# Handing a split adjacency to TensorE in halves of 1024 columns, and loading it in transfers of 512 KB

**Trace summary.** How to read it: one execution, slowest core, us unless ns; L and a number is a source line. 1 busy time by engine, 2 the same in 40 slices (tenths; PEclk the granted TensorE clock), 3 DMA queues, 4 the chain that set the end, 5 groups by cost and what they waited for, 6 DMA issues and landing times.

```text
span 1132.0 us, 12069 instructions
## 1 busy us (share of the span) xinstructions
PE 1044.4 (92%) x4592; PEld 833.7 (74%) x4592; DVE 821.9 (73%) x825; ACT 682.7 (60%) x806; POOL 73.8 (7%) x46
## 2 busy tenths in 40 slices
PE   1589997989999899999999899999999999999996
PEld 1478875878787777677767688777888788887885
DVE  6577876997565878644669787857648774488996
ACT  2787578544345675645467677757537763477773
POOL 0102032010010100001010100101000100001000
PEclk9999999999999999999999999999999999999999
DMA  9999998756455777634556799868858885599984
GB/s 385 422 422 419 421 411 334 281 202 237 173 186 181 270 299 278 235 138 160 188 205 256 287 364 348 324 239 294 333 177 336 317 345 185 186 330 322 356 308 169
DMA packets 44984, 320.40 MB, mean 283 GB/s; under 512 B 5120, under 2 KB 5376, under 8 KB 6528
## 3 DMA queue, kind: packets, MB, share of 16 engines
q1 hardware_dynamic: 44928, 319.64, 75.3%
HBM read 317.53 MB, written 2.10 MB: 282 GB/s over the span
## 4 chain that ended last, share of the span: by engine, by line
PE 34%; issue 14%; DVE 7%; ACT 5%; DMA 5%; POOL 2%; POOLq 0%; DVEq 0%; ACTq 0%
PE acc L1147 19%; PE acc L1171 10%; DVE a_low L1011 4%; ACT a_high L712 4%; DMA raw<-a_rows 3%; POOL rstd L563 2%; DMA raw<-a_cols 1%; PE E L1074 1%; PE E L1097 1%; PE E L1094 1%; ACT work L590 1%; DVE stats L730 1%; PE E L1101 1%; PE E L1100 1%; DVE mv L736 0%
## 5 line engine op out<-in xcount | busy, mean ns | idle before, releaser
L1011 DVE TENSOR_TENSOR a_low<-raw,a_high 128x2048 fp32r<-128x2048 f32 x250 | 569.6, 2289 | 223.1 <-ACT a_high L712 130.0
L712 ACT CAST a_high<-raw 128x2048 fp32r<-128x2048 f32 x186 | 353.3, 1909 | 191.1 <-PE acc L1171 116.3
L1147 PE MATMUL acc<-a_high,h_high 128*128 128x512 f32 x1280 | 409.5, 401 | 41.3 <-DVE h_low L892 18.3
L1147 PE MATMUL acc<-a_high,h_low 128*128 128x512 f32 x1280 | 399.7, 394 | 0.0
L1171 PE MATMUL acc<-a_low,h_high 128*128 128x512 f32 x1280 | 340.0, 395 | 15.0 <-DVE a_low L1011 14.7
L1147 PEld LDWEIGHTS acc<-a_high,h_high 128*128 128x128 f32 x1280 | 239.1, 190 | 102.5 <-issue 41.6
L1171 PEld LDWEIGHTS acc<-a_low,h_high 128*128 128x128 f32 x1280 | 240.1, 189 | 75.7 <-DVE a_low L1011 26.1
L1147 PEld LDWEIGHTS acc<-a_high,h_low 128*128 128x128 f32 x1280 | 243.4, 190 | 52.4
L707 ACT ACTIVATE a_high<-raw 128x1024 fp32r<-128x1024 f32 x128 | 134.2, 1051 | 85.0 <-PE acc L1171 83.3
L563 POOL TENSOR_TENSOR rstd<-veps,mhalf 128x8 f32<-128x8 f32 x12 | 39.7, 3310 | 791.2 <-DVE veps L739 791.2
L590 ACT ACTIVATE work<-x,shift,rstd 128x128 f32<-128x128 f32 x64 | 26.0, 482 | 26.1 <-DVE shift L752 26.1
(11 more groups left out here) (106 smaller groups left out, 503.3 us busy)
## 6 DMA issues: line engine op xcount, KB each, us to landing
raw<-a_rows SPq DMA_DIRECT2D x186, 1024.0 KB, 5.5
raw<-a_cols SPq DMA_DIRECT2D x89, 1024.0 KB, 5.6
held<-a_rows SPq DMA_DIRECT2D x14, 1024.0 KB, 12.8
held<-a_cols SPq DMA_DIRECT2D x11, 1024.0 KB, 12.4
x<-x_in SPq DMA_DIRECT2D x4, 512.0 KB, 11.8
out<-x SPq DMA_DIRECT2D x4, 512.0 KB, 7.9
par<-params SPq DMA_DIRECT2D x1, 707.5 KB, 14.6
brow<-rows SPq DMA_DIRECT2D x2, 64.0 KB, 12.4
```

The lines of the kernel that those rows point to most:

```text
L712: nc.scalar.copy(a_high[:, s % SPLIT, :], landed_in(unit)).then_inc(act_unit, 1)
L1011: nc.vector.tensor_tensor(a_low[:, s % SPLIT, :], new, a_high[:, s % SPLIT, :].bitcast(F32), ALU.subtract).then_inc(dve_unit, 1)
L1147: nc.tensor.matmul(acc[:, r.bank, bass.ts(c, BANK)], part[:, b, :], a_high[:, slot, column(jb, c)], start=unit == r.first and jb == 0 and ...
```

**Old kernel.**

| what | value |
|---|---|
| median of three runs | 1132.6 us |
| profiled execution, its own time | 1133.95 us |
| span of its profile | 1132.0 us |
| TensorE matmul, busy | 1044.4 us (92%) |
| VectorE, busy | 821.9 us (73%) |
| ScalarE, busy | 682.7 us (60%) |
| GpSimd, busy | 73.8 us (7%) |
| moved by DMA | 320.40 MB, mean 283 GB/s |

**Reference program.**

```python
def reference(x, adj, ...):
    h = jnp.maximum(_layernorm(x), 0.0)
    x = x + L0(h, adj)      # (d^-1/2 (A+I) d^-1/2) @ h @ W.T + b, d = row sums of A+I
    h = jnp.maximum(_layernorm(x), 0.0)
    x = x + L1(h, adj)      # relu((adj @ h) @ W_msg.T + b_msg), then a GRU cell
    h = jnp.maximum(_layernorm(x), 0.0)
    x = x + L2(h, adj)      # (A / row sums) @ h @ W_in + (A.T / column sums) @ h @ W_out
    h = jnp.maximum(_layernorm(x), 0.0)
    x = x + L3(h, adj)      # relu(inv_deg * (alpha A + (1-alpha) I) @ h @ W.T + b)
    return x
```

**Change tried.** The split buffers become rings of 6 halves of 1024 columns each (the same memory as 3 units). A half of `a_high` is counted when ScalarE has rounded it, when VectorE has subtracted it, and when TensorE has done its multiplications with it (`pe_high`, new); ScalarE writes a half again once TensorE's `a_high` products and VectorE are through with it, and no longer waits for the `a_low` products of the unit. A half of `a_low` has its own count (`pe_half`). So ScalarE and VectorE issue two operations of 1024 columns where they issued one of 2048 (ScalarE already issued two where it sums columns), and TensorE waits for each half. Each unit is loaded with two transfers of 512 KB, each with its own count and each released by VectorE's half of the earlier unit in that buffer. The list of visits is written in another form, with the same visits in the same order; the constants of the schedule keep their values.

```diff
-SPLIT = 3
+HIGH, LOW = 6, 6
...
-        a_high = sb("a_high", [P, SPLIT, JB * GC], F32R)
-        a_low = sb("a_low", [P, SPLIT, JB * GC], F32R)
+        a_high = sb("a_high", [P, HIGH, GC], F32R)
+        a_low = sb("a_low", [P, LOW, GC], F32R)
...
-        landed = [sem(f"landed{i}") for i in range(RAW + HELD)]
+        landed = [[sem(f"landed{i}_{jb}") for jb in range(JB)] for i in range(RAW + HELD)]
...
-                if old is not None:
-                    if LOADS[old][3]:
-                        sp.wait_ge(dve_unit, SPLIT_NO[old] + 1)
...
-                sp.dma_start(landed_in(unit), source).then_inc(landed[SLOT[unit]], 16)
+                for jb in range(JB):
+                    if old is not None and LOADS[old][3]:
+                        sp.wait_ge(dve_half, JB * SPLIT_NO[old] + jb + 1)
...
+                    mine = bass.ts(jb, GC)
+                    sp.dma_start(landed_in(unit)[:, mine], source[:, mine]).then_inc(landed[SLOT[unit]][jb], 16)
...
-                act.wait_ge(landed[SLOT[unit]], 16 * landings(unit))
-                wait(act, pe_unit, s - SPLIT + 1)
...
-                    nc.scalar.copy(a_high[:, s % SPLIT, :], landed_in(unit)).then_inc(act_unit, 1)
+                for jb in range(JB):
+                    h = JB * s + jb
+                    act.wait_ge(landed[SLOT[unit]][jb], 16 * landings(unit))
+                    wait(act, pe_high, h - HIGH + 1)
+                    wait(act, dve_half, h - HIGH + 1)
+                    target, source = a_high[:, h % HIGH, :], landed_in(unit)[:, bass.ts(jb, GC)]
...
+                        nc.scalar.copy(target, source).then_inc(act_half, 1)
...
-                    dve.wait_ge(act_unit, s + 1)
-                    wait(dve, pe_unit, s - SPLIT + 1)
-                    nc.vector.tensor_tensor(a_low[:, s % SPLIT, :], new, a_high[:, s % SPLIT, :].bitcast(F32),
-                                            ALU.subtract).then_inc(dve_unit, 1)
+                    for jb in range(JB):
+                        h = JB * s + jb
+                        dve.wait_ge(act_half, h + 1)
+                        wait(dve, pe_half, h - LOW + 1)
+                        nc.vector.tensor_tensor(a_low[:, h % LOW, :], new[:, bass.ts(jb, GC)],
+                                                a_high[:, h % HIGH, :].bitcast(F32), ALU.subtract).then_inc(dve_half, 1)
...
-                pe.wait_ge(act_unit, s + 1)
...
+                for jb in range(JB):
+                    b = j * GB + k * JB + jb
+                    pe.wait_ge(act_half, JB * s + jb + 1)
+                    for r in mine:
+                        for part in (h_high[LAYER[r.p] % 2], h_low[LAYER[r.p] % 2]):
...
+                    last.then_inc(pe_high, 1)
+                for jb in range(JB):
+                    b = j * GB + k * JB + jb
+                    pe.wait_ge(dve_half, JB * s + jb + 1)
...
-                last.then_inc(pe_unit, 1)
+                    last.then_inc(pe_half, 1)
```

More of the change, by code:

```diff
@@ L3 @@
 from contextlib import ExitStack
+import itertools
 N = 4096
@@ L59, in sweep @@
     return out
+PASSES = [[(2, 2, [0]), (3, 3, [0]), (2, 3, [0]), (1, 1, [0]), (1, 3, [0, 1]), (1, 2, [0, 1]), (0, 3, [0, 1]), (0, 2, [0, 1]), (0, 1, [0, 1])], [(3, 2, [1]), (2, 1, [1]), (0, 0, [1]), (2, 3, [1]), (1, 1, [1]), (1, 0, [1]), (2, 2, [1]), (2, 0, [1, 2]), (3, 0, [1, 2]), (3, 3, [1]), (3, 1, [1, 2])], [(3, 0, [3]), (3, 1, [3]), (3, 2, [3]), (2, 0, [3]), (2, 1, [3]), (3, 3, [3]), (2, 2, [3]), (3, 2, [2]), (3, 3, [2]), (2, 3, [3]), (2, 1, [2]), (2, 2, [2]), (2, 3, [2, 4]), (1, 0, [3]), (1, 1, [3]), (1, 2, [3]), (1, 3, [3]), (1, 3, [2, 4]), (1, 2, [2, 4]), (1, 0, [2]), (1, 1, [2]), (0, 0, [3]), (0, 1, [3]), (0, 2, [3]), (0, 3, [3]), (0, 3, [2, 4]), (0, 2, [2, 4]), (0, 1, [2, 4]), (0, 0, [2])], [(3, 3, [4]), (3, 2, [4]), (3, 1, [4]), (1, 1, [4]), (3, 0, [4]), (1, 0, [4]), (0, 0, [4]), (2, 1, [4]), (2, 2, [4]), (2, 0, [4])]]
@@ L62, in visits @@
 def visits():
[L65 to L80, removed]
@@ L82, in visits @@
-    out += [(g, j, [L3], "") for g, j in ((3, 3), (3, 2), (3, 1), (1, 1), (3, 0), (1, 0), (0, 0),
-                                          (2, 1), (2, 2), (2, 0))]
+    out, seen = [], set()
+    for g, j, products in itertools.chain(*PASSES):
+        first = products != [L2T] and (g, j) not in seen
+        if first:
+            seen.add((g, j))
+        out.append((g, j, products, "cols" if first else ""))
     return out
@@ L147, in same_kind_before @@
     return sum(load[4] == LOADS[unit][4] for load in LOADS[:unit])
-PASS_ENDS = [SWEEP] + [SWEEP + VU * visits for visits in (9, 20, len(VISITS) - 10, len(VISITS))]
+PASS_ENDS = [SWEEP + VU * sum(len(p) for p in PASSES[:n]) for n in range(len(PASSES) + 1)]
 SAVED_AFTER = {(L1, 3, 2)}
@@ L180, in runs @@
         r.has_partial = r.final and len(same) > 1
+        assert len(same) <= 2
     freed = [-1, -1]
@@ L193 @@
 RUNS = runs()
-TURN_AT, PROJECT_AT = {L0: -1, L1: 1, L3: -1}, {L0: 3, L2: 2, L2T: 2, L3: 3}
-MSG_AT, GATES_AT, MIX_AT = 2, (4, 6), 11
-TAKE_AT, SCALE_AT, HIGH_AT = 2, {L2: 5, L2T: 5, L3: 6}, {L0: 7, L1: 16, L2: 12}
-ACT_NORM_AT = {L1: (16, 16), L2: (10, 11)}
-ACT_MSG_AT, ACT_GATES_AT, ACT_NEW_AT = 4, (6, 9), (7, 10)
-OWN_AT, ADD_OWN_AT = {L0: -2, L1: 1, L3: -2}, (3, 1)
-RESIDUAL_AT = {L0: 5, L1: 13, L2: 6, L2T: 6, L3: 7}
-STATS_AT, NORM_AT, LOW_AT = {L0: (5, 5), L1: (13, 14), L2: (7, 8)}, {L0: 6, L1: 15, L2: 9}, {L0: 8, L1: 17, L2: 13}
-DVE_NEW_AT, DVE_MIX_AT = (6, 9), (8, 11)
+TURN_AT = {L0: -1, L1: 1, L3: -1}
+PROJECT_AT = {L0: 3, L2: 2, L2T: 2, L3: 3}
+MSG_AT = 2
+GATES_AT = (4, 6)
+MIX_AT = 11
+TAKE_AT = 2
+TAKE_LATER = {}
+SCALE_AT = {L2: 5, L2T: 5, L3: 6}
+HIGH_AT = {L0: 7, L1: 16, L2: 12}
+ACT_NORM_AT = {L1: (16, 16), L2: (10, 11)}
+ACT_MSG_AT = 4
+ACT_GATES_AT = (6, 9)
+ACT_NEW_AT = (7, 10)
+OWN_AT = {L0: -2, L1: 1, L3: -2}
+ADD_OWN_AT = (3, 1)
+RESIDUAL_AT = {L0: 5, L1: 13, L2: 6, L2T: 6, L3: 7}
+STATS_AT = {L0: (5, 5), L1: (13, 14), L2: (7, 8)}
+NORM_AT = {L0: 6, L1: 15, L2: 9}
+LOW_AT = {L0: 8, L1: 17, L2: 13}
+DVE_NEW_AT = (6, 9)
+DVE_MIX_AT = (8, 11)
+DEGREES_AT = 22
 ROW_STATS_AT = (-1, 2, 0, -3)
@@ L287, in take_unit @@
 def take_unit(r):
-    return (r.epilogue.start if r.final and r.p != L1 else r.closed) + TAKE_AT
+    start = r.epilogue.start if r.final and r.p != L1 else r.closed
+    return start + TAKE_AT + TAKE_LATER.get((r.p, r.g, r.final), 0)
 ACT_TAKES, DVE_TAKES = takes(False), takes(True)
@@ L419, in build_gnn @@
         rounded = sem("rounded")
-        landed = [sem(f"landed{i}") for i in range(RAW + HELD)]
-        act_unit = sem("act_unit")
-        dve_unit = sem("dve_unit")
-        pe_unit = sem("pe_unit")
+        landed = [[sem(f"landed{i}_{jb}") for jb in range(JB)] for i in range(RAW + HELD)]
+        act_half = sem("act_half")
+        dve_half = sem("dve_half")
+        pe_high = sem("pe_high")
+        pe_half = sem("pe_half")
         act_take = sem("act_take")
@@ L526, in _ @@
                 old = last_use_before(unit)
-                if old is not None:
-                    if LOADS[old][3]:
-                        sp.wait_ge(dve_unit, SPLIT_NO[old] + 1)
-                    elif LOADS[old][4] == SUMS_ON["S"]:
+                for jb in range(JB):
+                    if old is not None and LOADS[old][3]:
+                        sp.wait_ge(dve_half, JB * SPLIT_NO[old] + jb + 1)
+                    elif old is not None and LOADS[old][4] == SUMS_ON["S"]:
                         sp.wait_ge(act_summed, same_kind_before(old) + 1)
-                    else:
+                    elif old is not None:
                         sp.wait_ge(dve_summed, same_kind_before(old) + 1)
-                if SLOT[unit] >= RAW:
-                    assert unit < SWEEP
-                sp.dma_start(landed_in(unit), source).then_inc(landed[SLOT[unit]], 16)
+                    mine = bass.ts(jb, GC)
+                    sp.dma_start(landed_in(unit)[:, mine], source[:, mine]).then_inc(landed[SLOT[unit]][jb], 16)
                 if n in X_AFTER:
@@ L614, in take @@
             def take(r):
-                act.wait_ge(pe_unit, splits_before(r.closed))
+                act.wait_ge(pe_half, JB * splits_before(r.closed))
                 if r.final and r.p != L1:
@@ L700, in _ @@
                 s = SPLIT_NO[unit]
-                act.wait_ge(landed[SLOT[unit]], 16 * landings(unit))
-                wait(act, pe_unit, s - SPLIT + 1)
-                if sums == "cols":
-                    for jb in range(JB):
-                        b = j * GB + k * JB + jb
[L707 to L711, removed]
-                    nc.scalar.copy(a_high[:, s % SPLIT, :], landed_in(unit)).then_inc(act_unit, 1)
+                for jb in range(JB):
+                    h = JB * s + jb
+                    act.wait_ge(landed[SLOT[unit]][jb], 16 * landings(unit))
+                    wait(act, pe_high, h - HIGH + 1)
+                    wait(act, dve_half, h - HIGH + 1)
```

(63 more changed lines are left out.)

**Predicted.** The prediction took TensorE to bound most of the kernel, busy for 1044 of 1132 us. Its sum was 1132.6 - 25 (shorter waits) + 10 (added operations and waits), about 1118 us, with a range of 1102 to 1136 us.

**Outcome.** New time over old: 0.9858, so faster.

The changed kernel took 1116.28 us (median of four runs, 1115.26 to 1116.51) beside 1132.37 us for the kernel before on the same chip. The ratio is 0.9858, with a 95% interval of 0.9837 to 0.9880. The profiled execution has a span of 1114.6 us.

A forecast was written before the change was run, and what follows sets the result against it.

The forecast's parts named there:

- gross gain of 25 us: TensorE's waits for `a_low` (26.1 us) and `a_high` (11.6 us): at most 38 us to be had, two thirds counted.
- costs of 10 us: Added operations lengthen the chain by 4.5 us on ScalarE and 3.5 us on VectorE; twice the waits on TensorE add 2 us.
- The step that failed: At TensorE's waits: it starts 0.95 us earlier on late `a_high`, 1.1 us on late `a_low`; ScalarE runs further ahead.
- a term of the sum that was left at nothing: In the sweep, with DMA engines full at 420 GB/s, half-size transfers should move at nearly that rate; no time was counted.
- The rival: Sweep and last layer lose some 8 us each, only 10 us of stalls go: about 1148 us; chance of slower 0.20.
- the two stretches with little slack: Last layer (VectorE busy 90 of 100 us) and sweep (DMA full): added 0.19 us per unit and slower sweep in full.

**Why the prediction was right, and where it was not.**

**Direction, size and range were right, the size in part by luck.** The forecast was 1118 us from a gross gain of 25 us and costs of 10 us; measured were 1116.28 us beside 1132.37 us, ratio 0.9858 (0.9837 to 0.9880). The 25 us were two thirds of all waits of TensorE's weight loads for `a_low` and `a_high` (38 us). But the matmuls themselves were idle only 14.7 us ahead of `a_low` products, and most of the gain came from an overlap that the sum does not hold. Too large a price for the wrong steps stood in for the missing one.

**The main cause is the hand-over from ScalarE to VectorE in halves.** VectorE can subtract the first 1024 columns while ScalarE rounds the other 1024. With this hand-over alone in the kernel before, the time went from 1130.93 to 1112.54 us (ratio 0.9831, 0.9806 to 0.9856): it is enough. With this hand-over alone undone in the changed kernel, it went to 1137.56 us, above the 1130.93 of before (1.0052, 1.0033 to 1.0071): it is necessary. From the start of a unit's round to the end of its subtraction the median of all 264 units was 4.57 us before and 3.86 us with this hand-over alone. The waits of TensorE's weight loads for `a_low` after 440 us fell from 17.4 us to 2.2 us with it alone, and to 1.0 us with the whole change. A smaller part of the gain, some 3 us, comes with the two shorter subtractions even where nothing is handed over sooner: with them alone the kernel before took 1127.26 us beside 1130.62. The run with the hand-over alone holds them too.

**The step that failed is how TensorE comes to wait less.** The prediction let TensorE start on a first half (0.95 us sooner on `a_high`, 1.1 us sooner on `a_low`) and ScalarE run ahead after the earlier release. With TensorE made to wait for whole units, the changed kernel still took 1118.45 us (0.9881, 0.9862 to 0.9899), and its waits for `a_low` after 440 us stayed at 1.0 us. With the release of `a_high` put back behind the `a_low` products, it took 1118.33 us (0.9891, 0.9876 to 0.9906). Either is worth about 2 to 4 us there, which the intervals do not tell from nothing; the early release alone in the kernel before took 1125.76 us beside 1130.62 (0.9953, 0.9935 to 0.9971). It was right that a wait of TensorE is some 1 us and that half an operation is as long. But the overlap that removes it lies one engine upstream, between ScalarE and VectorE, where the prediction counted nothing.

**The costs: the operations about right, their effect not.** Two rounds cost 2 x 1054 - 1909 = 199 ns more (193 were counted), two subtractions 2 x 1220 - 2289 = 151 ns (190 were counted). The prediction let them lengthen the chain by 8 us in all. For the subtractions that was wrong: two of them alone, with no earlier hand-over, made the kernel faster, not slower (0.9967, 0.9951 to 0.9982). What was missed is probably GpSimd: its small operation `rstd` in each normalization took 3644 ns before and 2578 ns beside shorter subtractions, and VectorE's next step waited for it 10.7 us in all before and 2.7 us then. The chain before showed it, with 2% of the span on `rstd`. For two rounds alone there is no run. With the hand-over to VectorE undone, the changed kernel is slower than the one before (1137.56 against 1130.93 us), so what the change adds can cost time where nothing overlaps it.

**The first sweep over the matrix: a term of the sum that was left at nothing.** Transfers of 512 KB were said to move at nearly the old rate; between 100 and 150 us they moved 409 GB/s against 420. The last row sum of the sweep starts at 177.5 us, against 174.6 before and 173.2 with the loads of the changed kernel put back to 1 MB: some 3 to 4 us lost, which the 20.7 us gained behind the first message of layer 1 (at about 405 us) outweigh.

**The rival came in one place only.** It let the two stretches with little slack, the sweep and the last layer, take the added work in full, some 8 us each; the prediction gives no working for the 8. The sweep did get longer, by some 3 us. The last layer did not: from its first to its last transpose it takes 64.5 us before (1053.3 to 1117.8) and 63.7 us after (1036.7 to 1100.4), though between 1000 and 1100 us VectorE is busy for 96.6 us after and 90.3 before.

**Two rows that mislead.** VectorE's idle time ahead of a subtraction that ends with a round was 187.7 us before and 40.3 us after, which looks like the cause. With the hand-over alone it is the old 187.8 us, in a kernel that is 18 us faster. After the whole change VectorE waits 92.0 us for TensorE to free a half of `a_low` instead. VectorE's idle time costs nothing by itself; what counts is when the subtraction ends and whether TensorE is there first. The lines of before, by the rounds without and with column sums:

```profile
DVE a_low L1011 <- ACT a_high L712: 131.8, 83, 5.0
DVE a_low L1011 <- ACT a_high L707: 55.9, 25, 5.6
```

of the kernel after:

```profile
DVE a_low L1019 <- PE acc L1174: 92.0, 37, 4.9
...
DVE a_low L1019 <- ACT a_high L716: 30.6, 15, 6.0
...
DVE a_low L1019 <- ACT a_high L714: 9.7, 4, 6.9
```

and of the kernel with the hand-over alone:

```profile
DVE a_low L1014 <- ACT a_high L713: 132.5, 76, 6.3
DVE a_low L1014 <- ACT a_high L707: 55.3, 26, 4.8
```

The chain that ended last misleads too. It held 7% VectorE and 5% ScalarE before and 1% of each after. But with the hand-over to VectorE undone in the changed kernel, which is slower than the kernel before, it holds as little, and with the hand-over alone, 18 us faster, it holds 10% and 4%:

```profile
PE 31%; ACT 2%; DMA 2%; issue 1%; DVE 0%; ACTq 0%; DVEq 0%
```

```profile
PE 63%; issue 14%; DVE 10%; DMA 7%; ACT 4%; POOL 1%; SPq 0%; POOLq 0%; DVEq 0%; ACTq 0%
```

**What to carry to other kernels.**

Where one engine makes a tile and a second one works it on for a third, try halving the tile between the first two: their latencies then overlap. In this kernel that was worth more (1130.93 to 1112.54 us) than letting the third engine begin on a half (some 2 to 3 us, not clear of noise), though every operation pays its fixed cost twice (here 0.15 to 0.20 us). Where the DMA engines are full, halve the counts and the operations and leave the transfers whole: with everything else halved the sweep then ended 4.3 us sooner (173.2 against 177.5 us), though the intervals of the two total times overlap. Undo one hand-over at a time to find which one mattered, since a shorter wait of the last engine does not say at which hand-over it was won.

**What the runs showed of the hardware.**

In the profiled execution of the kernel before, one stall of TensorE cost clock too. TensorE paused for 2.66 us until 638.03 us, and then the granted clock fell, with 0.71 and 0.60 in the next two windows of 2.5 us, so that for part of them it was at the lower of its two levels (1.2 of 2.4 GHz). Windows of the kernel before:

```profile
637.50:640.00 2.50, 1.97 (x6) 1.56 (x7) 1.93 (x1) 2.50 (x3) 0.00 (x0) 0.71 0.29 121
640.00:642.50 2.50, 2.50 (x9) 1.95 (x8) 2.50 (x3) 1.59 (x1) 0.00 (x0) 0.60 0.38 69
```

By the granted clock of these two windows that cost 2.5 x (0.29 + 0.40) = 1.7 us. After the change the windows of 100 us from 400 to 1100 us all have a granted clock of 1.00; before, two of them have 0.98. In the kernel before with only the hand-over from ScalarE to VectorE in halves, TensorE paused just as long (2.63 us) ahead of the same product, and the granted clock stayed at 1.00. The window behind that pause, and the product that ended it:

```profile
630.00:635.00 5.00, 4.88 (x21) 3.72 (x21) 5.00 (x6) 5.00 (x6) 0.00 (x0) 1.00 0.54 174
...
629.77 0.73 PE L1151 MATMUL acc<-a_high,h_high 128*128 128x512 f32 x2 [2.63 <-ACT a_high L713]
```

So a pause of 2.6 us cost clock in one of these executions and none in the other. Ahead of the pause TensorE had been busy for 8.13 of 10 us in the first and for all 10 in the second; whether that made the difference is not shown. It is no part of the gain to count on either: over its runs on three chips the mean granted clock of the kernel before lay between 0.984 and 0.993, and after the change it was 0.988 to 0.989.

GpSimd's small operation `rstd` (128 x 8 elements, two inputs) lasted 3644 ns beside subtractions of 2289 ns and 2578 ns beside subtractions of 1220 ns: the difference of 1066 ns is that of the subtractions, 1069 ns. It looks as if it waits for one running subtraction to end. The Trainium skill, "SBUF — State Buffer", section "Who interferes with whom", says that a VectorE instruction with two inputs in SBUF contends with a GpSimd instruction that reads SBUF, because its second input comes through the shared read interface. These rows agree with it.

The full DMA engines moved 421 GB/s with packets of 8 KB and 408 GB/s with packets of 4 KB (10 to 150 us; before, then after):

```profile
DMA packets 8308, 58.96 MB, mean 421 GB/s; under 512 B 923, under 2 KB 923, under 8 KB 1307
```

```profile
DMA packets 15655, 57.07 MB, mean 408 GB/s; under 512 B 1737, under 2 KB 1737, under 8 KB 15648
```

An estimate from these two lines: one of 16 engines needs 8192 B / (421 / 16 GB/s) = 311 ns for 8 KB in one packet and 2 x 4096 B / (408 / 16 GB/s) = 321 ns in two, some 10 ns more. Whether this is a cost of each packet is not shown: there are twice as many transfers too, and with them the packets under 512 B went from 923 to 1737, so the same difference can be one of some 80 ns per engine for each transfer more (64 KB per engine are 8 times 8 KB). The Trainium skill, "DMA: Bandwidth & Descriptors", section "Why small descriptors are slow (HBM only)", gives a fixed overhead of about 3 cycles per packet on the DMA engines' internal bus. The rows agree that more packets for the same bytes are slower, but they cannot test that figure.
